# Attention's tail by heads, beta's rows read from PSUM, and the first decays and key products issued earlier

### What does this kernel compute?

```python
q = silu(dwconv_causal(x @ Wq.T, qc_w, qc_b))          # k and v alike, 4 taps
k = silu(dwconv_causal(x @ Wk.T, kc_w, kc_b)) * SCALE
v = silu(dwconv_causal(x @ Wv.T, vc_w, vc_b))
a = sigmoid(x @ Wa.T + ba); beta = sigmoid(x @ Wb.T + bb)   # beta: one value a head and token
def step(St, inp):
    Sk = einsum('bhij,bhj->bhi', St, kt)
    err = Sk - vt
    Sn = at[..., None] * St - (bt[..., None] * err)[..., None] * kt[:, :, None, :]
    return Sn, einsum('bhij,bhj->bhi', Sn, qt)
out = scan(step, 0, ...)
o = (out - mean(out)) * rsqrt(var(out) + 1e-5) * ln_g + ln_b
y = (o * sigmoid(x @ Wg.T)) @ Wo.T
```

### Which lines change?

- The order of projections has no beta items any more. Beta's row of a head, spread over the partitions, goes into a bank of its own pair right behind the projection of q, and VectorE reads it there twice: for beta times v (before on GpSimd) and for beta times k (before from a copy by ScalarE).
- The tail goes by heads, not by contiguous slices of 512. Gate projections alternate with the variances, six of them, and two come behind; ScalarE's sigmoids of the gates follow the exponentials; output products accumulate head by head in four banks instead of sequence by sequence in two.
- In a first chunk the last outputs of the recurrence are weighed ahead of the last rescaling of V, and the first transposes of the keys don't wait for V. ScalarE's first two row copies stand ahead of the last head's convolutions, and GpSimd's first decays ahead of its waits; in a second chunk its first key products wait for half of the state's use only.

```diff
     return mids if c else [mid for mid in mids if lowbit(mid) != mid]
 
 
-NJ = 5 * HG
+NJ = 4 * HG
 HALF = HG // 2
 
 
 def item_of(j):
 
-    hh, k = divmod(j, 5 * HALF)
-    if k < 2 * HALF:
-        return HALF * hh + k // 2, 3 + k % 2
-    k -= 2 * HALF
+    hh, k = divmod(j, 4 * HALF)
+    if k < HALF:
+        return HALF * hh + k, 3
+    k -= HALF
     return HALF * hh + k // 3, 2 - k % 3
...
     PJ = bank[0:4]
     GQ, GM, TR, RR = c.ps[:, 0:640], bank[2:4], bank[4:6], bank[6:8]
 
+    def gate_bank(hl):
+
+        return bank[(4 + hl) if hl < 4 else (2, 3, 0, 1)[hl - 4]]
+
     def out_bank(n):
...
         wait = waiter(pe, r)
         xc = xT[:, :, CW * ch:CW * ch + CW]
 
-        wait("ln_ready", 0)
-        wait("y_added", 0)
+        wait("gate_ready", 0)
         for j in range(NJ):
             hl, mat = item_of(j)
             if j >= 4:
                 wait("proj_taken", j - 3)
-            if mat < 4:
-                pe.wait_ge(s_wall[hl % HALF], 16 * (2 * r + 1 + hl // HALF))
-                for kt in range(KT):
-                    mm = pe.matmul(PJ[j % 4][:, :], wall[:, hl % HALF, mat, kt, :], xc[:, kt, :],
-                                   start=(kt == 0), stop=(kt == KT - 1))
-            else:
-                pe.wait_ge(s_bsplit, SPLIT)
-                pe.wait_ge(s_picked, 1)
+            pe.wait_ge(s_wall[hl % HALF], 16 * (2 * r + 1 + hl // HALF))
+            for kt in range(KT):
+                mm = pe.matmul(PJ[j % 4][:, :], wall[:, hl % HALF, mat, kt, :], xc[:, kt, :],
+                               start=(kt == 0), stop=(kt == KT - 1))
+            mm.then_inc(q["proj_done"], 1)
+            if mat == 2:
+                if hl == 0:
+                    pe.wait_ge(s_bsplit, SPLIT)
+                    pe.wait_ge(s_picked, 1)
+                    wait("y_added", 0)
+                if hl >= 2:
+                    wait("kq_ready", hl - 1)
+                    wait("w_ready", hl - 1)
                 col = g * HG + hl
-                mm = pe.matmul(PJ[j % 4][:, :], pick[0:3 * BC, col:col + 1].broadcast_to([3 * BC, P]),
-                               beta[0:3 * BC, CW * ch:CW * ch + CW], start=True, stop=True)
-            mm.then_inc(q["proj_done"], 1)
+                pe.matmul(TR[hl % 2][:, :], pick[0:3 * BC, col:col + 1].broadcast_to([3 * BC, P]),
+                          beta[0:3 * BC, CW * ch:CW * ch + CW], start=True, stop=True).then_inc(q["beta_done"], 1)
         wait("proj_taken", NJ)
+        wait("w_ready", HG)
         wait("kq_ready", HG)
         wait("silu_done", 3 * HG)
...
-        wait("o_ready", N8)
-
-        if ch == 0:
-            wait("v_ready", N8)
+        if ch:
+            wait("o_ready", N8)
+        else:
 
             def turn_keys(i):
                 if i >= 2:
@@ -553,6 +560,9 @@
                 mm.then_inc(q["kt_done"], 1)
                 if i >= 2:
                     wait("vt_out", i - 1)
+                elif i == 0:
+                    wait("o_ready", N8)
+                    wait("v_ready", N8)
                 for k in range(4):
                     mm = pe.transpose(bank[2 + i % 2][:, P * k:P * k + P], V[:, :, 4 * i + k], ident)
...
             wait("st_out", QUADS)
 
         pe.wait_ge(s_wg, 16 * (r + 1))
-        for hl in range(HG):
-            if hl >= 2:
-                wait("gate_ready", hl - 1)
+
+        def gate(hl):
+
+            if hl >= 6:
+                wait("ln_ready", 8)
             for kt in range(KT):
-                mm = pe.matmul(RR[hl % 2][:, :], wg[:, hl, kt, :], xc[:, kt, :], start=(kt == 0), stop=(kt == KT - 1))
+                mm = pe.matmul(gate_bank(hl)[:, :], wg[:, hl, kt, :], xc[:, kt, :], start=(kt == 0), stop=(kt == KT - 1))
             mm.then_inc(q["gate_done"], 1)
 
-        for i in range(8):
+        for i in range(HG):
+            if i < 6:
+                gate(i)
             wait("squared", i + 1)
             if i >= 2:
                 wait("ln_ready", i - 1)
             pe.matmul(bank[i % 2][:, :], ones, sq[i % 2], start=True, stop=True).then_inc(q["var_done"], 1)
+        gate(6)
+        gate(7)
 
         pe.wait_ge(s_wo, 16 * (r + 1))
-        wait("norm_ready", 8)
-        for b_ in range(B):
-            if b_ >= 2:
-                wait("y_added", b_ - 1)
-            for hl in range(HG):
-                mm = pe.matmul(bank[2 + b_ % 2][:, 0:HID], RP[:, 1, :, hl * B + b_],
-                               wo[:, hl, :], start=(hl == 0), stop=(hl == HG - 1))
-            mm.then_inc(q["y_done"], 1)
+        for hl in range(HG):
+            wait("norm_ready", hl + 1)
+            for b_ in range(B):
+                if hl == 0:
+                    wait("gate_ready", b_ + 1)
+                mm = pe.matmul(bank[4 + b_][:, 0:HID], RP[:, 1, :, hl * B + b_],
+                               wo[:, hl, :], start=(hl == 0), stop=(hl == HG - 1), skip_group_check=True)
+                if hl == HG - 1:
+                    mm.then_inc(q["y_done"], 1)
 
     def act_prog(act):
...
@@ -621,6 +638,15 @@
             dst = pairs([KQ[:, 1], K[:, :, :], W[:, :, :]][mat], hl)
             act.activation(dst, tokens(cv[i % 2]), ACT.Silu,
                            bias=vec[:, g, hl, 3 * TAPS + mat:3 * TAPS + mat + 1]).then_inc(q["silu_done"], 1)
+
+        def rows(n):
+
+            if n >= 2:
+                wait("v_ready", n - 1)
+            x = n % 2
+            act.copy(CE[:, x, :, 5, :], A[:, 8 * n:8 * n + 8:4, :])
+            act.copy(CE[:, x, :, 2, :], A[:, 8 * n + 3:8 * n + 8:4, :])
+            act.copy(CE[:, x, :, 8, :], tot[4][:, 2 * n:2 * n + 2, :]).then_inc(q["rows_ready"], 1)
 
         wait("scaled", 0)
...
             if mat == 3:
                 act.activation(pairs(A[:, :, :], hl), tokens(ps), ACT.Sigmoid, bias=vec[:, g, hl, NV - 1:NV])\
                    .then_inc(q["proj_taken"], 1)
-            elif mat == 4:
-                act.copy(pairs(KQ[:, 0], hl), tokens(ps)).then_inc(q["proj_taken"], 1)
             else:
                 i = conv_of(hl, mat)
+                if i == 3 * (HG - 1):
+                    wait("tots_ready", 1)
+                    rows(0)
+                    rows(1)
                 if i >= 2:
                     wait("conv_done", i - 1)
...
                 act.copy(ST[:, 4 * i:4 * i + 4, :].rearrange("p b i -> p (b i)"), RR[i % 2][:, :])\
                    .then_inc(q["st_out"], 1)
 
-        for hl in range(HG):
-            wait("gate_done", hl + 1)
-            act.activation(pairs(K[:, :, :], hl), tokens(RR[hl % 2][:, :]), ACT.Sigmoid).then_inc(q["gate_ready"], 1)
-
         wait("o_ready", N8)
-        for i in range(8 + 1):
-            if i < 8:
+        for i in range(HG + 1):
+            if i < HG:
                 if i >= 2:
                     wait("var_done", i - 1)
-                act.activation(sq[i % 2], Of[:, 512 * i:512 * i + 512], ACT.Square).then_inc(q["squared"], 1)
+                act.activation(tokens(sq[i % 2]), pairs(RP[:, 1], i), ACT.Square).then_inc(q["squared"], 1)
             if i:
                 wait("var_done", i)
                 act.activation(sd[:, 512 * (i - 1):512 * i], bank[(i - 1) % 2][:, :], ACT.Ln, bias=c.eps5)\
                    .then_inc(q["ln_ready"], 1)
-        wait("ln_ready", 8)
-        for i in range(8):
+        wait("ln_ready", HG)
+        for i in range(HG):
             l = sd[:, 512 * i:512 * i + 512]
             act.activation(l, l, ACT.Exp, scale=-0.5).then_inc(q["std_ready"], 1)
+        for hl in range(HG):
+            wait("gate_done", hl + 1)
+            act.activation(pairs(K[:, :, :], hl), tokens(gate_bank(hl)[:, :]), ACT.Sigmoid).then_inc(q["gate_ready"], 1)
 
     def state_place(i):
...
                     step(ins)
                     done()
             ins.then_inc(q["conv_done"], 1)
+            if mat == 1:
+                wait("silu_done", i)
+                wait("beta_done", hl + 1)
+                w = pairs(W[:, :, :], hl)
+                dve.tensor_tensor(w, w, tokens(TR[hl % 2][:, :]), ALU.mult).then_inc(q["w_ready"], 1)
             if mat == 0:
-
                 wait("silu_done", i)
-                wait("w_ready", hl + 1)
-                kq = pairs(KQ[:, 0], hl)
-                dve.scalar_tensor_tensor(out=kq, in0=pairs(K[:, :, :], hl), scalar=-SCALE, in1=kq,
+                wait("beta_done", hl + 1)
+                dve.scalar_tensor_tensor(out=pairs(KQ[:, 0], hl), in0=pairs(K[:, :, :], hl), scalar=-SCALE, in1=tokens(TR[hl % 2][:, :]),
                                          op0=ALU.mult, op1=ALU.mult).then_inc(q["kq_ready"], 1)
         if ch:
...
                 ins = dve.tensor_tensor(V[:, mid - 8:mid - 4, :], V4[:, :, :],
                                         tot[4][:, 2 * n + 1:2 * n + 2, :].broadcast_to([P, 4, NB]), ALU.mult)
                 m = 8
+                if mid == CH:
+                    step(ins)
+                    shift_outputs(n)
+                    weigh_outputs(n)
                 while mid % (2 * m) == 0:
```

(50 more changed lines are left out.)

### What does the profiler show before the change?

How to read it: one execution, slowest core, us unless ns; L and a number is a source line. 1 busy time by engine, 2 the same in 40 slices (tenths; PEclk the granted TensorE clock), 3 DMA queues, 4 the chain that set the end, 5 groups by cost and what they waited for, 6 DMA issues and landing times. The chain is left out here.

```text
span 2158.9 us, 19304 instructions
## 1 busy us (share of the span) xinstructions
PE 1540.5 (71%) x4898; PEld 910.3 (42%) x4902; DVE 1421.4 (66%) x2948; ACT 786.4 (36%) x1864; POOL 791.7 (37%) x1245
## 2 busy tenths in 40 slices
PE   6657877867677777776587778676787777538745
PEld 2235555643245555442355556432454554302222
DVE  4777677426757777347766775267577784479977
ACT  4533322246313222345332222364122222347533
POOL 1455354102345455104544551024445451006522
PEclk9879988888779888888799898887888898759986
DMA  3000000011100000011000000111000000200000
GB/s 116 32 20 1 1 1 1 1 39 39 39 0 1 1 1 1 20 39 39 20 1 1 1 1 1 39 39 39 0 1 1 1 1 1 73 0 0 0 0 20
DMA packets 11578, 34.05 MB, mean 16 GB/s; under 512 B 1864, under 2 KB 5328, under 8 KB 10448
## 3 DMA queue, kind: packets, MB, share of 16 engines
q1 hardware_dynamic: 11472, 32.84, 4.6%
HBM read 31.78 MB, written 1.05 MB: 15 GB/s over the span
## 5 line engine op out<-in xcount | busy, mean ns | idle before, releaser
L812 DVE SCALAR_TENSOR_TENSOR V<-V,vec 128x512 f32<-128x512 f32 x288 | 269.5, 949 | 105.2 <-ACT V L647 93.5
L382 PE MATMUL psum<-xT,wall 128*128 128x512 f32 x512 | 261.9, 658 | 72.5 <-ACT V L647 48.4
L423 PE MATMUL psum<-KQ,K 128*128 128x256 f32 x640 | 297.4, 584 | 3.4 <-ACT scr L674 1.9
L482 PE MATMUL psum<-scr,VT 128*128 128x128 f32 (+3 forms) x768 | 208.3, 386 | 79.4 <-issue 35.2
L935 DVE TENSOR_TENSOR RP<-RP,psum 128x128 f32<-128x128 f32 (+3 forms) x312 | 114.7, 403 | 142.2 <-PE psum L482 140.2
L423 PEld LDWEIGHTS psum<-KQ,K 128*128 128x128 f32 x640 | 165.9, 287 | 85.0 <-ACT scr L674 32.1
L382 PEld LDWEIGHTS psum<-xT,wall 128*128 128x128 f32 x512 | 102.5, 207 | 216.7 <-issue 104.3
L482 PEld LDWEIGHTS psum<-scr,VT 128*128 128x128 f32 x768 | 130.4, 222 | 140.0 <-issue 92.6
L448 PE MATMUL psum<-cst,V 128*128 128x128 f32 x320 | 90.1, 313 | 116.0 <-DVE V L983 57.6
L685 ACT COPY VT<-psum 128x128 f32<-128x128 f32 x320 | 78.9, 270 | 244.1 <-PE psum L448 243.3
L1113 POOL TENSOR_TENSOR scr<-K,KQ 128x192 f32<-128x192 f32 (+2 forms) x192 | 116.7, 634 | 80.8 <-DVE RP L830 64.6
(11 more groups left out here) (224 smaller groups left out, 3141.5 us busy)
## 6 DMA issues: line engine op xcount, KB each, us to landing
wall<-in_wall SPq DMA_DIRECT2D x32, 512.0 KB, 3.7
wall<-in_wg SPq DMA_DIRECT2D x4, 1024.0 KB, 4.8
wall<-in_wo SPq DMA_DIRECT2D x4, 1024.0 KB, 4.8
x<-in_x SPq DMA_DIRECT2D x1, 1024.0 KB, 6.1
V<-in_xT SPq DMA_DIRECT2D x1, 1024.0 KB, 7.7
f_w<-in_w1T SPq DMA_DIRECT2D x1, 1024.0 KB, 6.7
f_w<-in_w2T SPq DMA_DIRECT2D x1, 1024.0 KB, 8.8
f_w<-in_w3T SPq DMA_DIRECT2D x1, 1024.0 KB, 11.2
```

The lines of the kernel that those rows point to most:

```text
L382: mm = pe.matmul(PJ[j % 4][:, :], wall[:, hl % HALF, mat, kt, :], xc[:, kt, :], start=(kt == 0), stop=(kt == KT - 1))
L423: pe.matmul(out, kk, qq, start=True, stop=True).then_inc(q["gram_done"], 1)
L482: pe.matmul(out, VT[:, s % RV, :], rhs, start=True, stop=True, skip_group_check=True)\
L812: ins = dve.scalar_tensor_tensor(out=cv[i % 2], in0=raw[i % 2][:, B * k:B * k + CW], scalar=vec[:, g, hl, TAPS * mat + k:TAPS * mat + k + ...
```

### What were the times without the change?

| what | value |
|---|---|
| time, median of 3 runs | 2159.51 us (2155.29 to 2163.4) |
| profiled execution | 2161.0 us, span 2158.9 us |
| busy in the span | TensorE 1540.5 us (71%), VectorE 1421.4 (66%), GpSimd 791.7 (37%), ScalarE 786.4 (36%) |
| mean granted TensorE clock | 0.849 of full speed |
| convolution steps, VectorE, line 812 | 288 x 949 ns, idle before them 105.2 us, 93.5 of it on ScalarE's line 647 |
| beta times v, GpSimd, line 1078 | 32 x 1641 ns |

### What happened to the run time?

Run time went down by 5.0%.

The kernel took 2050.86 us (2049.42 to 2052.7, 4 runs) against 2158.72 us for the kernel before (4 runs; the table of the kernel before has the median of the first three): ratio 0.9499, 95% interval 0.948 to 0.9519, 108 us less. The forecast was 2075 us with a range of 2042 to 2112.

The account below looks back on a forecast made before the run. In the four attention rounds the head of each stage was taken as a chain, not one busy engine. 6.4 + 4.5 + 6.4 + 1 + 1.5 + 1.5 = 21.3 us a round, 85 in all: 2159.5 - 85 = 2075 us, range 2042 to 2112.

Parts of the forecast that it names:

- The tail: Attention rounds' tail: gates interleaved with variances gain 6.4 us, earlier finished heads 4.5 us, a round; 43.6 us in all.
- the stretch from the first gate to the exponentials: Tail: six gates and eight variances share TensorE, 19.1 us instead of 14.0 + 11.5, a gain of 6.4 us a round.
- The output products: Tail: first finished head near 455.0 where products started at 459.5, 4.5 us gained; their 17.3 us of TensorE work stay.
- W's product: Convolutions: moved from GpSimd to VectorE, costs about 0.7 us a head, 0.77 us comes back: nothing net.
- The gap before the fifth head: Projections: VectorE's 11.9 us idle falls to about 5.5 us with four A's ready ahead, a gain of 6.4 us a round.
- The round's start: Projections at the start of each attention round: a gain of 1 us a round.
- The rest: Reordered last outputs, early decays and key products: 1.5 + 1.5 us a round in the sum; 12 us in all.
- Weighing the last outputs ahead of V's rescaling: Recurrence's end in first chunks: the reordered last outputs may hide 3 us in two of four rounds.
- Early decays: GpSimd's work ahead of its waits: early decays and key products together may hide 1 to 2 us a round.
- earlier key products: Second chunks' first key products: together with the early decays they may hide 1 to 2 us a round.
- The contrary case: Slowdown not GpSimd's doing, W's products 26 us, bank waits as much, tail returns 40: near 2175 us; chance of slower 0.02.

### Why was the prediction right, and where it was off?

**The main cause.** The tail's new order gave half of the gain: with the tail alone changed, the kernel took 2105.63 us where the kernel before took 2160.68, 55 us of the 108, 47 of them in the tail's own stretches by the traces. The other half is almost all in the projections and convolutions, 47.8 us by the traces: 22.8 in VectorE's gap before the fifth head, 17.4 in the convolutions, 7.6 at the rounds' starts. The forecast was 85 us. Most of what it lacked is the 17.4 us of the convolutions, which it had at nothing.

**The tail, forecast 43.6 us, 50.2 by the traces.** The reading was that gate projections are TensorE's work, variances and logarithms wait on ScalarE, and the two can overlap down to TensorE's sum. In the first round the stretch from the first gate to the exponentials fell from 26.0 to 18.9 us (forecast: 6.4 less, measured 7.1). The output products were forecast to start 4.5 us sooner behind the exponentials, as the first heads are finished, and came 4.4 sooner; with products by sequence, waiting for all heads, the kernel took 2071.25 us, 20.4 more. The products themselves were held at 17.3 us; up to the next projection they took 16.5 in the first round, at a granted clock of 0.86, where it had been 0.83.

**W's product, the step that failed.** I held that moving W's product, beta times v, from GpSimd to VectorE would pay for itself: 0.7 us more a head, 0.77 back, nothing net. Done alone it made the kernel 14.9 us faster (2145.79 us). Both terms were mis-sized. The product costs 0.60 us from start to start, not 0.7, as successive operations overlap a little. The slowdown was read against twice a 2.33 us group, 4.66 us, while six undisturbed steps take 4.56: 0.87 comes back, not 0.77. And in second chunks VectorE also stood idle for 0.18 us before the third convolution of a head, waiting for an edge that GpSimd copied late; this stood in the rows read, but was left out of the sum. Together that is 0.6 - 0.87 = -0.27 us a head in first chunks and -0.45 in second ones; measured from head to head it was -0.31 and -0.57, 14 us in 32 heads. That this is nearly the 14.9 us of the whole kernel is in part luck: in the traces the convolutions were 16.7 us shorter, fifth heads included, and the recurrences 7.6 us longer, which the edit left alone. The mechanism was right: a GpSimd product that nobody reads, put in the same place of the new kernel, slowed the six steps from 4.56 to 5.21 us and the kernel by 27.6 us, of which these steps are 15.6 us.

**The gap before the fifth head, forecast 6.4 us a round less, measured 5.7.** The idea was that beta's items took two of the four banks in which projections can wait, so that only two decay projections (A) stood ready when the first half group ended. With only two A's let ahead the new kernel took 2067.19 us, 16.3 more. The forecast had full-speed projections only. Before, TensorE had idled 5.8 us in the second round and the clock granted over the gap was 0.69. After, TensorE idled 3.8 us in every round, and the new gaps, 7.2, 5.4, 6.7 and 5.9 us, had clocks of 0.56, 1.00, 0.75 and 0.80. Where the clock stayed full the gap was the 5.5 us forecast; in the other rounds the slower projections made it longer. So the clock takes a part of the gap before and after: with two ahead and no beta copies at all, the gap was again 11.4 us at a clock of 0.68, not the 9.2 that full-speed projections would give. Why the clock differed from round to round behind the same idle time stays open.

**The round's start, forecast 1 us a round, 7.6 us in all.** Later rounds gave 0.6 to 0.7. The first gave 5.6: there beta's preparation on VectorE ends at 27.5 us. Before, only one A stood ready by then, since beta's first product, second in the queue, waited for it; after, all four did, and the first convolution began at 33.1 instead of 38.9 us. I had read the rows of later rounds alone.

**The rest, forecast 12 us, measured 9, of which some 4.6 are the change's.** Weighing the last outputs ahead of V's rescaling gave 0.8 and 1.5 us in the two first chunks, not 3 (26.85 us from the last V to the first gate before, 26.02 and 25.40 after): before, 4.73 us of rescaling stood ahead of the outputs, but now VectorE waits 2.44 us for the query products of TensorE. Early decays gave nothing in first chunks (3.7 us from the last beta product to the recurrence's first operation before, 3.8 after); earlier key products gave 1.1 and 1.5 us in second chunks. The other 4 us lie inside the recurrences, which the change left alone: 1.0, 0.5 and 3.3 us less in the first, third and fourth, 0.7 more in the second. The granted clock there rose by 0.014 and 0.016 in the first and fourth; whether that is the cause stays open.

**The contrary case**, a kernel slower at 2175 us, took W's products as 26 us of pure cost, waits for beta's banks as the same again, and a tail that gives back 40 us to a lower clock (these three add up to 2167 us, not 2175). None cost what it said. The slowdown was that of GpSimd's product, as the product that nobody reads shows. TensorE did wait for beta's banks, 27 us in ten waits, the longest 5.6 us in the fifth head of the second round, but VectorE had no idle time behind any of them. And the output products ran at a granted clock of 0.84 to 0.91, where it had been 0.83 to 0.87.

### What carries over to other kernels?

Where two stages of a chain wait on different engines, sum the work of each engine over both: the larger sum is a first estimate of the interleaved stage, and here it was met within 0.3 us. Before an operation is moved to the engine that limits, measure what the engine it leaves does to it: count the slower steps and the idle time that its signals cause, from start to start, and not by durations. Where results wait in few buffers behind an in-order queue, look at what fills the buffers: two small items took half of the banks here and made half of a gap of 12 us a round. And read a short gap in every round before a clock is blamed or ruled out: the four gaps here are the same in the program, and ran at 0.56 to 1.00 of full clock.

### What did the runs show of the hardware?

**VectorE beside GpSimd.** The longest convolution step after took 5.048 us where the median is 0.752. It began at 500.67 us, 0.02 us behind GpSimd's 2048-column table product of 4.52 us, and ended 0.55 us behind its end: as if it waited the whole of that. Where an input lies makes a difference. With beta in SBUF the longest of W's 32 products took 1.743 us, with beta in PSUM 0.684. Each kernel has the same case in the second round, W's product beginning 0.39 us behind a table product of 1.59 us: it takes 1.74 us with beta in SBUF and 0.67 with beta in PSUM (then instructions of one line, minimum/median/maximum ns). The kernel after:

```profile
L827 DVE SCALAR_TENSOR_TENSOR V<-V,vec x288: 739/752/5048, 33.1 to 1406.6; 128x512 f32<-128x512 f32 x144
...
L838 DVE TENSOR_TENSOR W<-W,psum x32: 674/679/684, 37.5 to 1404.4; 128x512 f32<-128x512 f32 x32
...
507.99 1.59 POOL L1106 TENSOR_TENSOR tot<-tot 128x512 f32<-128x512 f32 x1
508.38 0.67 DVE L838 TENSOR_TENSOR W<-W,psum 128x512 f32<-128x512 f32 x1
```

and the kernel before with W's product on VectorE:

```profile
L822 DVE TENSOR_TENSOR W<-W,KQ x32: 676/683/1743, 43.1 to 1479.3; 128x512 f32<-128x512 f32 x32
...
538.79 1.59 POOL L1084 TENSOR_TENSOR tot<-tot 128x512 f32<-128x512 f32 x1
539.18 1.74 DVE L822 TENSOR_TENSOR W<-W,KQ 128x512 f32<-128x512 f32 x1
```

The Trainium skill, page "SBUF — State Buffer", section "Who interferes with whom", says that a VectorE instruction with two SBUF inputs contends with a GpSimd instruction that reads SBUF, and that one with at most one SBUF input, outside the two-port modes, does not; these lines agree. By that rule beta's place in PSUM is part of why the new product is safe beside the tables, while the convolutions, with both inputs in SBUF, still pay there: 10.81 us for six steps. It saves little time by itself, as only two of the 32 products with beta in SBUF took the longer time: the convolutions come to 285.1 us with beta in SBUF and 284.7 in the kernel after.

**The granted clock.** In the gap before the fifth head of the second round it was 0.69 of full speed before, after 5.8 us without TensorE's work, and a projection of four matmuls took 3.78 us where it takes 1.98 at full clock. It ran at the lower of the clock's two levels, 1.2 of 2.4 GHz. In the kernel after, the same projection took 3.78, 1.98, 3.26 and 2.47 us in the four rounds, each time after 3.8 us without work, so the idle time just before doesn't settle the level by itself.

```profile
524.96 3.78 PE L382 MATMUL psum<-xT,wall 128*128 128x512 f32 x4 [5.76 <-ACT A L636]
```

**A weight transfer near the path.** As projections now follow the output products at once, TensorE waited for weights of the second round's first half group, a small 0.23 us:

```profile
453.64 5.42 PE L384 MATMUL psum<-xT,wall 128*128 128x512 f32 x12 [0.23 <-DMA wall<-in_wall]
```
